# Attention scores as 64 by 64 products without zero blocks, keys scaled on ScalarE, query norms in three parts

## Chip, cores and metric

One core of a Trainium2 chip. The metric is the device time of one execution in microseconds (us). PE is TensorE, PEld its weight loads, DVE VectorE, ACT ScalarE, POOL GpSimd, SP SyncE.

## The reference

x is (32, 64, 256) in float32. Four layers follow one another: an attention with 16 query heads of 64 and one shared key and value head, with a learned null key; a second attention with decay; a mixture of 8 experts with two shared ones; a dense layer. The change touches the first, cut here to what matters:

```python
xn = ln(x, g_norm)
q = (xn @ Wq).reshape(b, n, HEADS, DIM_HEAD).transpose(0, 2, 1, 3)
kv = xn @ Wkv
k, v = (kv[..., :DIM_HEAD], kv[..., DIM_HEAD:])
k = jnp.concatenate([nk, k], axis=1)          # one null key: 65 keys
v = jnp.concatenate([nv, v], axis=1)
q = l2norm(q) * q_scale
k = l2norm(k) * k_scale
sim = jnp.einsum('bhid,bjd->bhij', q, k) * SCALE
sim = sim + attn_bias
attn = jax.nn.softmax(jnp.where(m, jnp.where(causal, neg, sim), neg), axis=-1)
out = jnp.einsum('bhij,bjd->bhid', attn, v)
```

## The kernel before

The 2048 tokens are 16 tiles of 128 rows, two batches of 64 tokens each. A software pipeline (`pipeline`, with a `body` for each engine) works in step i on several tiles at once: scores of tile i, the projection to queries, keys and values of tile i+1, the layer norm of tile i+2, the values and output of tiles i-1 and i-2, the second attention of tile i-3. Each engine's instructions stand in an order written out by hand, and semaphores join the engines. Steps 4 to 13 are a loop on the chip, those before and after are written out.

The order on PE in a step: output projection of tile i-2 (line 1331 and the helper lines 307 and 308); transpose of the normed keys (1336); transposes of the normed queries in two halves (1343); transposes of xn for the next tile (1349), which write the same PSUM bank 0 as the key transpose; a product of the second attention (1356); the scores (1365); its next product (1371); transposes of the probabilities (1381); the projection (helper lines 302 to 304) into banks 3, 2 and 1, each of which has to be free of scores first; values, and the rest.

The scores of before: for each pair of heads c and each batch b one product, with the two heads of 64 dimensions stacked to 128 rows. The stationary operand is 64 queries, `qT[:, c, b*S:(b+1)*S]`; the moving one is `kblk[:, b, :]`, 128 rows by 130 columns, in which each head's half of the rows holds the 65 keys in its own 65 columns and zeros in the other's. The two batches write partitions 0 to 63 and 64 to 127. A float32 product shows as two matmuls (passes) in the trace, so 16 products are 32.

Where `kblk` comes from: DVE copies the transposed keys out of PSUM (kT, line 959), POOL multiplies them by key and query scales into the two half blocks (kblk, line 530, two instructions), and PE waits for that. The normed keys kn2 (line 1041) are made on DVE just before the normed queries qn (line 1047, three instructions).

The norms: ACT squares the three banks of the projection (sq, line 671), DVE sums the squares (ss, line 1008) and clamps them (sc, line 1011) in two parts, one of the last bank's five columns and one of the other twelve (`NORM_PARTS`), POOL raises them to the power -0.5 (rn, line 551).

DVE's order around this in a step: qn, the kT copy, xn (line 963), the low half of the values (vblk_l, line 969, four instructions), layer norm statistics of an earlier tile (947 to 953), the low half of the transposed xn (xnT_l, line 976, which needs ACT's xnT_h of line 650), a product for the second attention (at, line 981), the addition of the bias to the scores (sim, line 988, three instructions, one per bank), the maximum (995), low halves (999, 1003), the sums of squares, the low half of the outputs (oT_l, line 1026), the softmax denominator (den, line 1029), the residual (1035), kn2.

Of the kernel before, what the change touches and what calls it, by code (L numbers as in the profile page):

```python
# [8 lines left out]
ALU = mybir.AluOpType  # L9
# [38 lines left out]
def adaln_attention_ffn(nc, a, out):  # L48
    ctx = ExitStack()
    with ctx:  # L50
# [39 lines left out]
        with ExitStack() as first:  # L90
# [35 lines left out]
            kT = s1('kT', [P, P])  # L126
            kblk = s1('kblk', [P, 2, 2 * NK])
# [97 lines left out]
        for n in '''ld_x0 ld_x1 ld_x2 ld_rows ld_qkv ld_q2 ld_out ld_att ld_mlp ld_cols ld_mask ld_late st_rel ld_bias ld_u ld_f st_out  # L225
# [5 lines left out]
                    kT_t kT kblk vblk qT_t qT sim_t biasm sim mx simc pe den rden pr  # L231
# [24 lines left out]
        NORM_PARTS = ((2 * QH, H + 1), (0, 2 * QH))  # L256
# [146 lines left out]
        def _(e):  # L403
# [19 lines left out]
            def constants():  # L423
# [11 lines left out]
                e.memset(kblk[:, :, :], 0.0).then_inc(sems['pc'], 1)  # L435
                e.wait_ge(sems['pc'], upto('pc'))
# [40 lines left out]
            def after_first_projection():  # L477
                e.wait_ge(sems['rn'], 2)
                e.wait_ge(sems['ln1_rs'], 2)
                e.wait_ge(sems['v_null'], 2)  # L480
                for r in range(2):
                    for b in range(2):
                        last = e.tensor_copy(kblk[r * DH:(r + 1) * DH, b, r * NK + S:r * NK + S + 1], colsc[r * DH:(r + 1) * DH, NKK:NKK + 1])
                last.then_inc(sems['p_tables'], 1)
# [34 lines left out]
            def body(i, par, live, part):  # L519
                if live(0):  # L520
                    e.wait_ge(sems['kT'], due(i + 1))
                    e.wait_ge(sems['sim_t'], due(NB3 * i))
                    e.wait_ge(sems['rn'], due(2 * (i + 1)))
# [4 lines left out]
                    for r in range(2):  # L528
# [18 lines left out]
                if live(1):  # L547
                    e.wait_ge(sems['qn'], due(NB3 * (i + 1)))
                    for n, (lo, hi) in enumerate(NORM_PARTS):
                        e.wait_ge(sems['ss_c'], due(2 * (i + 1) + n + 1))  # L550
# [31 lines left out]
        def _(e):  # L582
# [58 lines left out]
            def body(i, par, live, part):  # L641
                if live(0):
                    e.wait_ge(sems['sim_t'], due(NB3 * i))
# [22 lines left out]
                if live(1):  # L666
                    e.wait_ge(sems['ss'], due(2 * (i + 1)))
# [17 lines left out]
                if live(1):  # L685
# [4 lines left out]
                    last.then_inc(sems['v_h'], 1)  # L690
                if live(-2):
# [123 lines left out]
        def _(e):  # L815
# [139 lines left out]
            def body(i, par, live, part):  # L955
                if live(0):
                    e.wait_ge(sems['kT_t'], due(i + 1))
                    e.wait_ge(sems['kblk'], due(i))
                    e.tensor_copy(kT[:, :], bank[0][:, 0:P]).then_inc(sems['kT'], 1)
# [22 lines left out]
                if live(0):  # L982
                    e.wait_ge(sems['biasm'], due(i + 1))
                    e.wait_ge(sems['pe'], due(i))
                    for m, c in enumerate(BANKS3):
                        n = min(QH, H - QH * c)
                        e.wait_ge(sems['sim_t'], due(NB3 * i + m + 1))
                        e.tensor_tensor(sim[:, QH * c:QH * c + n, :], bank[1 + c][:, 0:n * NK].rearrange('p (h k) -> p h k', k=NK), biasm[:, QH * c:QH * c + n, :], ALU.add).then_inc(sems['sim'], 1)  # L988
# [16 lines left out]
                def sums(n):  # L1005
                    lo, hi = NORM_PARTS[n]
                    e.wait_ge(sems['sq'], due(NB3 * (i + 1) + (1, NB3)[n]))
                    e.reduce_sum(ss[:, lo:hi], sq[:, lo:hi, :], AX_X).then_inc(sems['ss'], 1)  # L1008
                    e.wait_ge(sems['ss'], due(2 * (i + 1) + n + 1))
                    e.wait_ge(sems['rn'], due(2 * (i + 1)))  # L1010
# [10 lines left out]
                if live(1):  # L1021
                    sums(1)
                if live(-1):
# [13 lines left out]
                if live(1):  # L1037
                    e.wait_ge(sems['rn'], due(2 * (i + 1) + 1))
                    e.wait_ge(sems['kT_t'], due(i + 1))
                    e.wait_ge(sems['v_h'], due(i + 2))  # L1040
                    e.tensor_scalar(kn2[:, :, :], bank[NB3][:, QB - 2 * DH:QB - DH].rearrange('p (o d) -> p o d', o=1).to_broadcast([P, 2, DH]), rn[:, H:H + 1], None, ALU.mult).then_inc(sems['kn2'], 1)
                    e.wait_ge(sems['qT_t'], due(2 * (i + 1)))
                    for c in BANKS3:
                        n = min(QH, H - QH * c)
                        if c < NB3 - 1:
                            e.wait_ge(sems['rn'], due(2 * (i + 2)))
# [214 lines left out]
        def _(e):  # L1261
# [61 lines left out]
            def body(i, par, live, part):  # L1323
# [21 lines left out]
                if live(1):  # L1345
                    e.wait_ge(sems['xn'], due(i + 2))
                    e.wait_ge(sems['kT'], due(i + 1))
                    for k in range(KD):
                        last = e.transpose(bank[0][:, k * P:(k + 1) * P], xn[:, k * P:(k + 1) * P], ident[:, :])
                    last.then_inc(sems['xnT'], 1)  # L1350
                at_step(after_xnT, i)
                if live(-3):
# [4 lines left out]
                    last.then_inc(sems['sc_t'], 1)  # L1357
                if live(0):
                    e.wait_ge(sems['kblk'], due(i + 1))
                    e.wait_ge(sems['vblk'], due(i + 1))  # L1360
                    for c in reversed(range(HP)):
                        if c % 4 == 3:
                            e.wait_ge(sems['qT'], due(2 * i + (1 if c > 4 else 2)))
                        for b in range(2):
# [320 lines left out]
```

## Time and profile before

| | us |
|---|---|
| median of three runs | 550.42 |
| lowest and highest | 544.74, 551.81 |
| the profiled execution, its own time | 552.52 |
| its span, first to last instruction | 550.7 |

| engine | busy us | share of the span |
|---|---|---|
| PE | 483.4 | 88% |
| PE weight load | 430.0 | 78% |
| DVE | 374.5 | 68% |
| POOL | 278.0 | 50% |
| ACT | 248.9 | 45% |

The profile is one execution. Matmuls are pipelined and their ends are modelled, so a busy PE is not one at its peak. An idle time is put down to the instruction whose signal came last before it ended. Up to about 50 us the kernel loads and prepares, then the attention steps run to about 290 us, and the router, the experts and the dense layer follow.

### The profile page before, as it was taken

How to read it: one execution, taken by the hardware profiler on the slowest of the kernel's cores; microseconds unless marked ns; L12 is line 12 of the kernel's file. 1: busy time of each engine (PE TensorE's matmuls, PEld its weight loads, DVE VectorE, ACT ScalarE, POOL GpSimd, SP SyncE). 2: the span in 40 equal slices, each digit the busy share in tenths (PEclk: the TensorE clock that was granted, in tenths of full speed). 3: DMA queues.
4: the chain of work that ended last, by engine and by line, in shares of the span. 5: the costliest groups of instructions: out<-in, count | busy, mean ns of one | idle time of the engine just before them, and what ended most of it. 6: DMA issues, size and time to landing. Idle time of an engine off the chain costs nothing.

```text
span 550.7 us, 10833 instructions
## 1 busy us (share of the span) xinstructions
PE 483.4 (88%) x3449; PEld 430.0 (78%) x3449; DVE 374.5 (68%) x943; ACT 248.9 (45%) x510; POOL 278.0 (50%) x265
## 2 busy tenths in 40 slices
PE   4856889999999999999998847689989669999997
PEld 1645778998888898999887736579989548898986
DVE  5767999999999999998857257167666434444522
ACT  3315565555545555646532112136665323444442
POOL 3857788787878788787613717500000434234100
PEclk9977999999999999999988968779999969999999
DMA  8360007355270901000101212255663212112111
GB/s 272 88 166 19 11 2 255 99 174 180 90 263 11 341 0 29 0 30 1 32 1 42 102 39 95 88 182 153 195 209 112 91 39 67 59 58 80 35 40 38
DMA packets 51613, 52.14 MB, mean 95 GB/s; under 512 B 6644, under 2 KB 49014, under 8 KB 51576
## 3 DMA queue, kind: packets, MB, share of 16 engines
q1 hardware_dynamic: 47956, 42.98, 24.8%
q0 software_dynamic: 3072, 8.39, 4.8%
q8 instruction: 21, 0.34, 0.3%
q10 hardware_dynamic: 548, 0.28, 0.2%
q14 instruction: 16, 0.13, 0.1%
HBM read 22.03 MB, written 29.62 MB: 94 GB/s over the span
## 4 chain that ended last, share of the span: by engine, by line
PE 42%; issue 20%; POOL 15%; DVE 10%; DMA 4%; ACT 4%; another core or an unknown queue 3%; SPq 1%; POOLq 1%; DVEq 0%; ACTq 0%
PE bank L302 7%; PE bank L304 6%; PE bank L303 6%; POOL biasm L512 5%; PE bank L307 4%; PE bank L308 3%; POOL rn L551 3%; PE bank L1636 3%; PE bank L1365 2%; POOL wu_l L516 2%; DMA slot_y<-yb 1%; POOL yg L573 1%; POOL pr L537 1%; POOL rs L555 1%
## 5 line engine op out<-in xcount | busy, mean ns | idle before, releaser
L573 POOL DMA_INDIRECT yg<-slot_y,yrow x32 | 34.3, 1071 | 125.5 <-DMA slot_y<-yb 80.0
L551 POOL TENSOR_TENSOR rn<-sc,half 128x5 f32<-128x5 f32 (+1 forms) x32 | 55.2, 1727 | 26.6 <-DVE sc L1011 26.6
L1248 DVE TENSOR_TENSOR hl<-hw,hh 128x512 fp32r<-128x512 f32 x32 | 22.2, 692 | 58.3 <-ACT hw L810 58.3
L808 ACT ACTIVATE hh<-bank,late 128x512 fp32r<-128x512 f32 x32 | 22.0, 689 | 54.7 <-PE bank L1636 42.2
L302 PE MATMUL bank<-wqkv_h,xnT_h 128*128 128x384 f32 x96 | 38.7, 403 | 5.1 <-DVE sim L988 5.1
L564 POOL DMA_INDIRECT slot_x<-xs,posi x32 | 31.4, 982 | 21.5 <-DVE posi L1110 12.3
L671 ACT ACTIVATE sq<-bank 128x384 f32<-128x384 f32 (+1 forms) x48 | 22.7, 474 | 39.2 <-PE bank L304 23.6
L546 POOL TENSOR_TENSOR sim<-sim,mx 128x1040 f32<-128x1040 f32 x16 | 31.3, 1956 | 16.8 <-DVE mx L995 16.4
L512 POOL TENSOR_TENSOR biasm<-bias,mneg 128x1040 f32<-128x1040 f32 x16 | 37.4, 2339 | 2.6 <-issue 2.6
L307 PE MATMUL bank<-wout_h,oT_h 128*128 128x256 f32 x128 | 33.9, 301 | 2.4 <-DVE oT_l L1026 2.4
L1365 PE MATMUL bank<-kblk,qT 128*64 128x130 f32 x512 | 32.4, 280 | 2.8 <-POOL kblk L530 1.7
L303 PE MATMUL bank<-wqkv_l,xnT_h 128*128 128x384 f32 x96 | 34.0, 354 | 0.0
L304 PE MATMUL bank<-wqkv_h,xnT_l 128*128 128x384 f32 x96 | 33.9, 353 | 0.0
L537 POOL TENSOR_TENSOR pr<-pe,rden 128x1024 f32<-128x1024 f32 x16 | 30.4, 1903 | 6.5 <-DVE rden L1032 4.6
L1365 PEld LDWEIGHTS bank<-kblk,qT 128*64 128x64 f32 x512 | 28.6, 139 | 6.0 <-ACT qT L646 3.5
L307 PE MATMUL bank<-w_h,hh 128*128 128x256 f32 x128 | 32.6, 287 | 0.0
L646 ACT ACTIVATE qT<-bank 128x512 f32<-128x512 f32 x32 | 17.5, 595 | 33.3 <-PE bank L1343 33.3
L308 PE MATMUL bank<-wout_l,oT_h 128*128 128x256 f32 x128 | 32.5, 290 | 0.0
L1008 DVE TENSOR_REDUCE ss<-sq 128x5 f32<-128x320 f32 (+1 forms) x32 | 23.0, 717 | 13.5 <-ACT sq L671 13.3
L308 PE MATMUL bank<-w_l,hh 128*128 128x256 f32 x128 | 32.0, 283 | 0.0
L302 PE MATMUL bank<-wu_h,bxT_h 128*128 x80 | 25.0, 313 | 3.7 <-DVE bxT_l L1197 3.7
L307 PEld LDWEIGHTS bank<-wout_h,oT_h 128*128 128x128 f32 x128 | 25.5, 199 | 2.9 <-issue 2.9
(311 smaller groups left out, 1594.4 us busy)
## 6 DMA issues: line engine op xcount, KB each, us to landing
slot_x<-zrow SPq DMA_DIRECT2D x4, 4352.0 KB, 14.4
xq<-slot_x SPq DMA_DIRECT2D x40, 128.0 KB, 2.1
slot_y<-yb SPq DMA_DIRECT2D x20, 256.0 KB, 2.3
fstage<-in_f_W SPq DMA_DIRECT2D x4, 512.0 KB, 4.5
out<-p_all SPq DMA_DIRECT2D x8, 256.0 KB, 2.1
xs<-in_x SPq DMA_DIRECT2D x1, 1536.0 KB, 9.4
raw_out<-in_c_Wout SPq DMA_DIRECT2D x1, 1024.0 KB, 8.7
stage<-in_m_wgate SPq DMA_DIRECT2D x8, 128.0 KB
```

Of the source, the lines that this page charges most:

```text
L302: e.matmul(dst, stat[0], mov[0], start=start, stop=False, **kw)
L303: e.matmul(dst, stat[0], mov[1], start=False, stop=False, **kw)
L304: return e.matmul(dst, stat[1], mov[0], start=False, stop=stop, **kw)
L307: e.matmul(dst, stationary, moving[0], start=start, stop=False, **kw)
L308: e.matmul(dst, stationary, moving[1], start=False, stop=False, **kw)
L512: e.tensor_tensor(biasm[:, :, :], bias[:, :, :], (mneg[:, i:i + 1, :] if isinstance(i, int) else mneg[:, bass.ds(i, 1), :]).to_broadcast([ ...
L537: e.tensor_tensor(pr[:, :].rearrange('p (h k) -> p h k', h=H), pe[:, :, 0:S], rden[:, :].rearrange('p (h o) -> p h o', o=1).to_broadcast([ ...
L546: e.tensor_tensor(sim[:, :, :], sim[:, :, :], mx[:, :].rearrange('p (h o) -> p h o', o=1).to_broadcast([P, H, NK]), ALU.subtract).then_inc ...
L551: e.tensor_tensor(rn[:, lo:hi], sc[:, lo:hi], half[:, lo:hi], ALU.pow).then_inc(sems['rn'], 1)
L564: e.indirect_dma_start(out=xdram.ap()[:, :], out_offset=bass.IndirectOffsetOnAxis(ap=posi[:, t, r:r + 1], axis=0), in_=xs[:, t, :], in_off ...
L573: e.indirect_dma_start(out=yg[:, g % 2, r, t, :], out_offset=None, in_=ydram.ap()[:, :], in_offset=bass.IndirectOffsetOnAxis(ap=yrow[:, g ...
L1365: last = e.matmul(bank[1 + c // PB][b * S:(b + 1) * S, c % PB * 2 * NK:(c % PB + 1) * 2 * NK], qT[:, c, b * S:(b + 1) * S], kblk[:, b, :], ...
```

## The change

Scores are one product for each head half r (rows 0 to 63 or 64 to 127 of the transposed queries and keys), head pair c and batch b: 64 rows, 64 queries, 65 keys. The key operand is `kh`, 128 rows by 2 batches by 65, both halves of the rows alike, without zero blocks. Even heads go to bank 2, odd heads to bank 1, and the last pair (c = 7) to bank 3, where its second half waits for its first (sc7). The additions of the bias follow that order: 2 heads, then 7 even ones, then 7 odd ones.

ACT makes `kh` in one copy with a scale, straight from the key transpose's bank, and makes kn2 behind the value copies. DVE loses both copies, POOL both kblk instructions and the zeroing at the start; the null key is written by one copy instead of four. The norms are in three parts of 5, 6 and 6 columns.

On PE the product of line 1356 stands ahead of the transposes of xn. The first of these transposes follows the waits for kh, vblk and half of the queries; the second stands behind the scores of pairs 7 (first half), 6, 5 and 4.

```diff
-        NORM_PARTS = ((2 * QH, H + 1), (0, 2 * QH))
+        NORM_PARTS = ((2 * QH, H + 1), (QH, 2 * QH), (0, QH))
+        LAST_PAIR = HP - 1
+
+        def score_place(r, c):
+            return (bank[3], r * NK) if c == LAST_PAIR else (bank[2 - r], c * NK)
+
+        def score_part(t, m):
+            return t[:, 2 * LAST_PAIR:H, :] if m == 0 else t[:, m - 1:2 * LAST_PAIR:2, :]
...
(POOL)
                 if live(0):
-                    e.wait_ge(sems['kT'], due(i + 1))
-                    e.wait_ge(sems['sim_t'], due(NB3 * i))
-                    e.wait_ge(sems['rn'], due(2 * (i + 1)))
+                    e.wait_ge(sems['rn'], due(NB3 * (i + 1)))
...
-                    for r in range(2):
-                        head = slice(r * DH, (r + 1) * DH)
-                        last = e.tensor_tensor(kblk[head, :, r * NK:r * NK + S], kT[head, :].rearrange('p (b s) -> p b s', b=2), colsc[head, KQS:KQS + 1].rearrange('p (o s) -> p o s', o=1).to_broadcast([DH, 2, S]), ALU.mult)
-                    last.then_inc(sems['kblk'], 1)
-                    e.wait_ge(sems['kblk'], due(i + 1))
...
(ACT)
                 if live(0):
-                    e.wait_ge(sems['sim_t'], due(NB3 * i))
+                    e.wait_ge(sems['kT_t'], due(i + 1))
+                    e.activation(kh[:, :, 0:S], bank[0][:, 0:P].rearrange('p (b s) -> p b s', b=2), ACT.Copy, scale=col(KQS)).then_inc(sems['kh'], 1)
...
                     last.then_inc(sems['v_h'], 1)
+                    e.wait_ge(sems['rn'], due(NB3 * (i + 1) + 1))
+                    e.wait_ge(sems['kT_t'], due(i + 1))
+                    e.activation(kn2[:, :, :], bank[NB3][:, QB - 2 * DH:QB - DH].rearrange('p (o d) -> p o d', o=1).to_broadcast([P, 2, DH]), ACT.Copy, scale=rn[:, H:H + 1]).then_inc(sems['kn2'], 1)
...
(DVE)
-                if live(0):
-                    e.wait_ge(sems['kT_t'], due(i + 1))
-                    e.wait_ge(sems['kblk'], due(i))
-                    e.tensor_copy(kT[:, :], bank[0][:, 0:P]).then_inc(sems['kT'], 1)
...
-                        e.tensor_tensor(sim[:, QH * c:QH * c + n, :], bank[1 + c][:, 0:n * NK].rearrange('p (h k) -> p h k', k=NK), biasm[:, QH * c:QH * c + n, :], ALU.add).then_inc(sems['sim'], 1)
+                        e.tensor_tensor(score_part(sim, m), score_bank(m), score_part(biasm, m), ALU.add).then_inc(sems['sim'], 1)
...
                 if live(1):
                     sums(1)
+                    sums(2)
...
-                    e.tensor_scalar(kn2[:, :, :], bank[NB3][:, QB - 2 * DH:QB - DH].rearrange('p (o d) -> p o d', o=1).to_broadcast([P, 2, DH]), rn[:, H:H + 1], None, ALU.mult).then_inc(sems['kn2'], 1)
+                    e.wait_ge(sems['kn2'], due(i + 2))
...
(PE)
+                def score(r, c):
+                    dst, lo = score_place(r, c)
+                    head = slice(r * DH, (r + 1) * DH)
+                    for b in range(2):
+                        last = e.matmul(dst[b * S:(b + 1) * S, lo:lo + NK], qT[head, c, b * S:(b + 1) * S], kh[head, b, :], start=True, stop=True)
+                    return last
+
+                def xn_transpose(k):
+                    if live(1):
+                        e.wait_ge(sems['xn'], due(i + 2))
+                        e.wait_ge(sems['kh'], due(i + 1))
+                        ins = e.transpose(bank[0][:, k * P:(k + 1) * P], xn[:, k * P:(k + 1) * P], ident[:, :])
+                        if k == KD - 1:
+                            ins.then_inc(sems['xnT'], 1)
                 if live(0):
-                    e.wait_ge(sems['kblk'], due(i + 1))
+                    e.wait_ge(sems['kh'], due(i + 1))
                     e.wait_ge(sems['vblk'], due(i + 1))
-                    for c in reversed(range(HP)):
-                        if c % 4 == 3:
-                            e.wait_ge(sems['qT'], due(2 * i + (1 if c > 4 else 2)))
-                        for b in range(2):
-                            last = e.matmul(bank[1 + c // PB][b * S:(b + 1) * S, c % PB * 2 * NK:(c % PB + 1) * 2 * NK], qT[:, c, b * S:(b + 1) * S], kblk[:, b, :], start=True, stop=True)
-                        if c % PB == 0:
-                            last.then_inc(sems['sim_t'], 1)
+                    e.wait_ge(sems['qT'], due(2 * i + 1))
+                xn_transpose(0)
+                if live(0):
+                    score(0, LAST_PAIR).then_inc(sems['sc7'], 1)
+                    for c in (6, 5, 4):
+                        for r in (1, 0):
+                            score(r, c)
+                    e.wait_ge(sems['sc7'], due(i + 1))
+                    e.wait_ge(sems['qT'], due(2 * i + 2))
+                xn_transpose(1)
+                at_step(after_xnT, i)
+                if live(0):
+                    score(1, LAST_PAIR).then_inc(sems['sim_t'], 1)
+                    for c in (3, 2, 1, 0):
+                        for r in range(2):
+                            last = score(r, c)
+                            if c == 0:
+                                last.then_inc(sems['sim_t'], 1)
```

## Rows read from the trace of the kernel before

**Rows 1.** The page's first part: busy us, share of the span, instructions.
```profile
PE 483.4 (88%) x3449; PEld 430.0 (78%) x3449; DVE 374.5 (68%) x943; ACT 248.9 (45%) x510; POOL 278.0 (50%) x265
```
**Rows 2.** Stretch of one step: PE, PEld, DVE, ACT, POOL busy (count), PEclk, DMA share, GB/s.
```profile
199.50:214.90 15.40, 15.21 (x127) 13.91 (x126) 14.21 (x38) 8.73 (x20) 13.17 (x12) 1.00 0.10 26
```
**Rows 3.** Chain that ended last: start us, us, piece; scores of tiles 2 and 15.
```profile
64.18 1.99 PE bank L1365 x32
...
264.45 2.00 PE bank L1365 x32
```
**Rows 4.** Timeline of DVE, 184 to 216: start us, us, engine, instruction, [idle before <-releaser].
```profile
200.32 0.34 DVE L1041 TENSOR_SCALAR kn<-bank,rn 128x128 f32<-128x128 f32 x1
200.58 1.34 DVE L1047 TENSOR_TENSOR qn<-bank,rn 128x256 f32<-128x256 f32 x3
201.84 0.28 DVE L959 COPY kT<-bank 128x128 f32<-128x128 f32 x1
202.04 0.40 DVE L963 TENSOR_SCALAR xn<-xs,mv,rs 128x256 f32 x1
202.36 0.92 DVE L969 TENSOR_TENSOR vblk_l<-bank,vblk_h 64x64 fp32r<-64x64 f32 x4
...
204.17 0.41 DVE L976 TENSOR_TENSOR xnT_l<-bank,xnT_h 128x256 fp32r<-128x256 f32 x1
...
209.16 0.48 DVE L1008 TENSOR_REDUCE ss<-sq 128x5 f32<-128x320 f32 x1
...
211.40 0.95 DVE L1008 TENSOR_REDUCE ss<-sq 128x12 f32<-128x768 f32 x1 [0.77 <-ACT sq L671]
...
212.47 1.40 DVE L1026 SCALAR_TENSOR_TENSOR oT_l<-bank,colsc,oT_h 128x512 fp32r<-128x512 f32 x2
...
215.67 0.34 DVE L1041 TENSOR_SCALAR kn<-bank,rn 128x128 f32<-128x128 f32 x1
215.93 0.41 DVE L1047 TENSOR_TENSOR qn<-bank,rn 128x256 f32<-128x256 f32 x1
```
**Rows 5.** Timeline of PE, 180 to 215, same columns.
```profile
188.16 1.99 PE L1365 MATMUL bank<-kblk,qT 128*64 128x130 f32 x32 [0.19 <-POOL kblk L530]
...
201.51 1.12 PE L1343 MATMUL bank<-ident,qn 128*128 128x128 f32 x8
202.50 0.44 PE L1349 MATMUL bank<-ident,xn 128*128 128x128 f32 x2
...
203.51 1.99 PE L1365 MATMUL bank<-kblk,qT 128*64 128x130 f32 x32
205.44 0.71 PE L1371 MATMUL bank<-at,zn 128*128 128x128 f32 x4
...
210.68 0.39 PE L302 MATMUL bank<-pT_h,vblk_h 128*128 128x512 f32 x1
```
**Rows 6.** Timeline of POOL, 184 to 216.
```profile
202.52 0.85 POOL L530 TENSOR_TENSOR kblk<-kT,colsc 64x128 f32<-64x128 f32 x2 [0.23 <-POOL biasm L512]
...
212.64 2.28 POOL L551 TENSOR_TENSOR rn<-sc,half 128x12 f32<-128x12 f32 x1 [1.55 <-DVE sc L1011]
```
**Rows 7.** Timeline of ACT, 184 to 216.
```profile
203.18 0.39 ACT L650 ACTIVATE xnT_h<-bank 128x256 fp32r<-128x256 f32 x1
...
212.83 1.06 ACT L684 ACTIVATE pe<-sim 128x1040 f32<-128x1040 f32 x1
213.79 0.89 ACT L689 ACTIVATE vblk_h<-bank 64x64 fp32r<-64x64 f32 x4
```
**Rows 8.** Timelines of PE in short windows: score passes, a float32 product, smallest products.
```profile
203.51 0.33 PE L1365 MATMUL bank<-kblk,qT 128*64 128x130 f32 x2
203.51 0.44 PE L1365 MATMUL bank<-kblk,qT 128*64 128x130 f32 x4
...
197.42 1.05 PE L1424 MATMUL bank<-znT,mqk 128*128 128x128 f32 x8
...
267.88 0.94 PE L1492 MATMUL bank<-late 64*2 64x8 f32 x32
```

More of the change, by code:

```diff
@@ L125, in adaln_attention_ffn @@
             qT = s1('qT', [P, HP, P])
-            kT = s1('kT', [P, P])
-            kblk = s1('kblk', [P, 2, 2 * NK])
+            kh = s1('kh', [P, 2, NK])
             vblk_h = s1('vblk_h', [P, 2, 2, P], F32R)
@@ L230, in adaln_attention_ffn @@
                     mv1 ln1_ve ln1_rs xn xnT xnT_h xnT_l qkv sq ss ss_c rn qn kn2 v_h
-                    kT_t kT kblk vblk qT_t qT sim_t biasm sim mx simc pe den rden pr
+                    kT_t kh sc7 vblk qT_t qT sim_t biasm sim mx simc pe den rden pr
                     pT_t pT_h pT_l av_t oT_h oT_l wo_t mv2 ln2_ve ln2_rs zn
@@ L255, in adaln_attention_ffn, with score_bank @@
         BANKS3 = tuple(reversed(range(NB3)))
-        NORM_PARTS = ((2 * QH, H + 1), (0, 2 * QH))
+        NORM_PARTS = ((2 * QH, H + 1), (QH, 2 * QH), (0, QH))
[4 more added lines that the diff above has]
+            return t[:, 2 * LAST_PAIR:H, :] if m == 0 else t[:, m - 1:2 * LAST_PAIR:2, :]
+        def score_bank(m):
+            n = (2, LAST_PAIR, LAST_PAIR)[m]
+            return bank[3 - m][:, 0:n * NK].rearrange('p (h k) -> p h k', k=NK)
         FIRST_I, LAST_I = (-2, NT + 2)
@@ L477, in after_first_projection @@
             def after_first_projection():
-                e.wait_ge(sems['rn'], 2)
+                e.wait_ge(sems['rn'], NB3)
                 e.wait_ge(sems['ln1_rs'], 2)
                 e.wait_ge(sems['v_null'], 2)
-                for r in range(2):
-                    for b in range(2):
-                        last = e.tensor_copy(kblk[r * DH:(r + 1) * DH, b, r * NK + S:r * NK + S + 1], colsc[r * DH:(r + 1) * DH, NKK:NKK + 1])
-                last.then_inc(sems['p_tables'], 1)
+                e.tensor_copy(kh[:, :, S], colsc[:, NKK:NKK + 1].to_broadcast([P, 2])).then_inc(sems['p_tables'], 1)
                 e.wait_ge(sems['p_tables'], upto('p_tables'))
@@ L984, in body @@
                     e.wait_ge(sems['pe'], due(i))
-                    for m, c in enumerate(BANKS3):
-                        n = min(QH, H - QH * c)
+                    for m in range(NB3):
                         e.wait_ge(sems['sim_t'], due(NB3 * i + m + 1))
-                        e.tensor_tensor(sim[:, QH * c:QH * c + n, :], bank[1 + c][:, 0:n * NK].rearrange('p (h k) -> p h k', k=NK), biasm[:, QH * c:QH * c + n, :], ALU.add).then_inc(sems['sim'], 1)
+                        e.tensor_tensor(score_part(sim, m), score_bank(m), score_part(biasm, m), ALU.add).then_inc(sems['sim'], 1)
                 if live(-2):
@@ L1344, in body @@
                         last.then_inc(sems['qT_t'], 1)
[L1345 to L1351, printed above, removed]
                 if live(-3):
```

22 lines of the change are left out of this document (7 added, 15 removed).

## The prediction

> **What bounds the kernel now.** I read the busy shares first [rows 1]: PE 88%, DVE 68% of the span. These are means over stages, so the next view is the stretches of one attention step [rows 2]: in 15.40 us PE is busy 15.21, DVE 14.21, POOL 13.17, at a granted clock of 1.00. Two engines are nearly full there and neither is full alone. The change lies wholly in these steps. The chain rows of the scores give their number and length [rows 3]: from 64.18 to 264.45 there are thirteen steps, (264.45 - 64.18) / 13 = 15.41 us each. Everything after 270 us (router, experts, last layer) is untouched.
>
> Next, which wait closes the loop from one step to the next. In the steady step I count from the start of the query scaling on DVE, line 1047, at 200.58; this is t = 0, and the next one is at 215.93, t = 15.35 [rows 4]. DVE has one real wait in that step, 0.77 us at the sum of squares (211.40), for the last square on ACT. Going round: query scaling on DVE, query transposes on PE (201.51), scores (203.51), probability transposes, projection (over when the value product starts at 210.68), square on ACT, sum on DVE, and from there DVE runs without a gap to the next query scaling. So the loop runs through both engines: shortening only one stretch pays if that stretch lies on it [rows 4, 5].
>
> Before the scores PE waits a little: at 188.16 the row shows 0.19 us for kblk of POOL, and in the step shown the scores start 0.14 us after POOL's kblk has ended (202.52 + 0.85 = 203.37) [rows 5, 6].
>
> **What the change does to the loop, part by part.** I split the period at xnT_l (line 976), which in the step shown starts at 204.17, t = 3.59. Before: 3.59 us up to it, 11.76 after it.
>
> *After xnT_l.* (a) kn2 goes to ACT: kn2 held DVE from 200.32 to 200.58, so 0.26 less [rows 4]. On ACT it stands behind the exponential and the value copies; the exponential ends at 212.83 + 1.06 = 213.89, the four 64x64 copies took 0.89, and a 128x128 copy costs less than the 0.39 of xnT_h's 128x256, so kn2 is ready near 215.2, before 215.67 when DVE asks for it [rows 7]. If that cover went, up to 0.39 would be added. (b) The norms come in three parts. The sum over five heads took 0.48, over twelve 0.95 [rows 4], so six take about 0.55 (estimate on that line). The clamp behind a sum adds 0.12 (211.40 to 212.47 less 0.95). The second of three sums now fits into the 0.77 us wait, and the third has only 384 columns to do once the last square is there; in DVE's total, one part of 1.07 becomes two of 0.67, +0.27. POOL's power of twelve columns took 2.28; two of six do not end later, and POOL has room. (c) The wait of 0.77 goes: with the delay found below, DVE comes to the sum later than the square. (d) The three score additions have the same 1040 columns in the same number of instructions; nothing. Together 11.76 - 0.26 + 0.27 - 0.77 = 11.00.
>
> *Up to xnT_l.* The kT copy leaves DVE (201.84 to the next start at 202.04, 0.20 less), so vblk_l ends at t = 2.70 - 0.20 = 2.50 instead of 2.70 (202.36 + 0.92 = 203.28) [rows 4]. The scaled keys now come from ACT, a copy of under 0.39 us behind the key transpose, while PE still transposes queries: hidden, and POOL's two kblk instructions (0.85) and their wait go. But the xn transposes (202.50, before the scores today [rows 5]) move behind the wait for vblk and behind half of the scores, and xnT_l needs them. That is the price:
> - PE resumes after vblk. Today 0.14 us passes from the last releaser to the first matmul; behind the vblk wait there now stand three more (qT, xn, kh). Bounds: 0.13, if they are free, and 0.5, if each costs that again. I take 0.3, the middle: t = 2.80.
> - First xn transpose 0.11, then the array changes from full matrices to 64 by 64 tiles. At the other end of the scores today a change shows: last pass at 205.50 - 0.27 = 205.23, next matmul 205.44, which is 0.21 where 0.11 is usual [rows 5, 8], so 0.10 each. Scores start at t = 3.01.
> - The cost of the scores. A pass of a plain 128-column float32 product takes (1.05 - 0.275) / 7 = 0.111 us, and each score product runs two passes of 130 columns [rows 8]. Yet the score rows grow by 0.11 per two passes (x2 in 0.33, x4 in 0.44), so the two batches, in different columns of the array, run at once. New: 64 passes of 65 columns, 0.057 each (half of 0.111, rounded up). Whether the two head halves (rows of the array) also run at once, no row shows. Bounds: all four at once, 0.114 per head pair, 0.91 us per step; columns only, 1.82 us, against 1.77 today (16 times 0.111). I take four at once, as the rows show no loss between the two halves that do differ today. First half of the scores (busiest quarter: four products) 0.46, so with the change back to full matrices 3.57.
> - The wait sc7: the first pair ends at 3.01 + 0.07 + 0.27 = 3.35, and again several waits stand in a row, 0.3 (0.13 to 0.5): second xn transpose at t = 3.65. Here the sequence of waits ends later than the scores.
> - Result 0.27, xnT_h 0.39, hand-overs 0.06: xnT_l at t = 4.37 instead of 3.59. DVE comes to it at 2.50 + 0.89 = 3.39, so it now idles 0.98 here.
>
> The trace has smaller products too. The 32 smallest products (8 columns) start (0.94 - 0.17) / 31 = 0.025 us apart [rows 8]. The Trainium skill, "TensorEngine Tiling (Array Packing)", Instruction Overhead, says each matmul carries about 60 cycles, so small ones gain nothing more from packing. By it the first half would take 28 times 0.025 = 0.70 instead of 0.46, and the second transpose would start at 3.81: 0.16 more a step, 2 us in all, inside the forecast's own span.
>
> *The sum.* 4.37 + 11.00 = 15.37 us per step, against 15.35: +0.02, 13 steps, +0.3 us. The few steps before 64 us have no steady loop (cold clock, a bias table from a DMA) and the same trade; I count nothing. Profiled, the kernel took 552.52 us with a span of 550.7; the median of the runs shown is 550.42, and the sum goes on that: 550.7 us. The gain on three engines is real and is given back at one new wait. With both rows of waits at 0.13 (then the scores end last, xnT_l at 4.12) the step is 15.12, minus 3.0 us in all; at 0.5 it is 15.77, plus 5.5: 547 to 556.
>
> **Rivals.**
> 1. *Two at once, not four:* the head halves take turns, or a product's second pass must start before the next product may. Either way a product takes 0.057, the first half 14 times that, 0.80, and the second transpose starts at 3.01 + 0.80 + 0.10 = 3.91 instead of 3.65: +0.26 a step, 554. For it: no row proves the other. Against the first: the halves go to different banks and read different rows. Against the second: the first two passes of today's scores lie within 0.33 us of 203.51 though one alone lasts about 0.3 (0.275 in the plain product), so the second starts at once and not 0.111 later [rows 8]. By the Trainium skill, "TensorE: Matmul & The Clock Gate", What overlaps and what doesn't, matmuls start and end strictly in program order. If the two passes of one product follow each other in the program, rows 8 speak against that page between column halves.
> 2. *Faster, DVE full:* the new wait at xnT_l vanishes and DVE's own work is the bound, 15.35 - 0.77 - 0.20 - 0.26 + 0.27 = 14.39 a step, -0.96 times 13: 538. Against: even at the low bounds DVE waits 0.7 there. It needs waits and scores cheaper than any bound here.
> 3. *Slower, the array empties at each change of head half.* Place: the 16 blocks of scores in a step. At 0.10 each (today's price of a change) the first half takes 0.80 + 0.7, the second 1.03 + 0.9; xnT_l comes 0.86 later, and the additions of banks 2 and 1 wait another 0.84: +1.7 a step, 573. It decides against the change from about 0.05 per block on. For it: the 0.10 at the ends. Against: a change of column half costs nothing today.
>
> **How the numbers follow.** My forecast 0.58; two at once 0.18; DVE full 0.10; emptying 0.14. The first two lie within 2%, about what a measurement of this kernel can tell from no change (539.4 to 561.4): same 0.76. Faster by more 0.10, slower by more 0.14. The likeliest case alone spans 547 to 556; the range leaves out case 3 and little else: from case 2's 538 to 561, a little over case 1 with the high bounds of the waits (554 + 5.5).
>
> **What would show it.** Right: in a steady step the scores take about 1.6 us from the first xn transpose to the last start; DVE's wait moves from the sum (0.77) to xnT_l (about 1.0, released by ACT); kn2 and kh on ACT wait for nobody; step 15.1 to 15.8. Wrong: DVE without a gap of over 0.3 at xnT_l (case 2); score passes 0.2 apart where the head half changes (case 3); PE, not DVE, setting the query transposes.

## The result and the profile after

The changed kernel took 553.91 us (median of 15 runs, 552.52 to 554.70), the kernel before beside it 546.53 (median of 15, 544.74 to 551.81); the ratio is 1.0104, 95% interval [1.0073, 1.0135]. In a later series with both (experiment 8) it was 553.73 against 550.63, ratio 1.0060 [1.0028, 1.0093]. The kernel before comes mostly in two groups, at about 545 and at about 551 us, while all 25 runs of the changed kernel lie between 551.78 and 555.40, so the ratio moves with the share of each group; the steady attention steps, which the change touches, repeat to 0.02 us in two traces of each kernel (experiments 8 and 11), so from here on they are compared step by step. Below stand the page's busy shares, then two neighbouring steps as stretches (columns as in [rows 2]), of the changed kernel.

```profile
span 551.5 us, 11864 instructions
PE 478.5 (87%) x3961; PEld 425.8 (77%) x3961; DVE 373.3 (68%) x943; ACT 260.6 (47%) x542; POOL 268.4 (49%) x245
```
```profile
171.07:186.81 15.74, 14.88 (x159) 13.53 (x159) 14.19 (x38) 9.24 (x21) 12.80 (x10) 1.00 0.53 173
186.81:202.55 15.74, 14.71 (x159) 13.44 (x158) 14.12 (x39) 9.06 (x21) 10.93 (x9) 1.00 0.40 135
```

In [rows 2] a step held 15.21 us of PE and 14.21 of DVE in 15.40. Now PE has 0.3 to 0.5 less to do, DVE about as much, and the step is longer: neither engine became fuller, a wait grew. The timeline of PE of the changed kernel (start us, us, engine, instruction, idle before and its releaser) gives the scores of tiles 2 and 15 first, then one steady step:

```profile
63.55 0.68 PE L1350 MATMUL bank<-kh,qT 64*64 64x65 f32 x28
...
266.98 1.25 PE L1350 MATMUL bank<-kh,qT 64*64 64x65 f32 x64
```
```profile
189.86 0.30 PE L1357 MATMUL bank<-ident,xn 128*128 128x128 f32 x1 [0.55 <-ACT qT L645]
190.09 0.68 PE L1350 MATMUL bank<-kh,qT 64*64 64x65 f32 x28
190.70 0.33 PE L1357 MATMUL bank<-ident,xn 128*128 128x128 f32 x1
190.96 0.80 PE L1350 MATMUL bank<-kh,qT 64*64 64x65 f32 x36
192.24 0.71 PE L1384 MATMUL bank<-at,zn 128*128 128x128 f32 x4 [0.48 <-DVE at L979]
```

(266.98 - 63.55) / 13 = 15.65 us a step, against 15.41 [rows 3]: 0.24 more, 3.2 us in 13 steps. In the profiled executions 0.6 is won ahead of tile 2 (63.55 against 64.18) and 1.8 behind tile 15 (551.5 - 266.98 = 284.5 against 550.7 - 264.45 = 286.3), so the spans differ by only 0.8; whether that comes of the change is not shown, since the stretches outside the steps also vary between traces of one kernel (experiments 8 and 11). The same step on DVE:

```profile
186.81 1.34 DVE L1041 TENSOR_TENSOR qn<-bank,rn 128x256 f32<-128x256 f32 x3
188.07 0.50 DVE L961 TENSOR_SCALAR xn<-xs,mv,rs 128x256 f32 x1
188.50 0.92 DVE L967 TENSOR_TENSOR vblk_l<-bank,vblk_h 64x64 fp32r<-64x64 f32 x4
...
191.56 0.42 DVE L974 TENSOR_TENSOR xnT_l<-bank,xnT_h 128x256 fp32r<-128x256 f32 x1 [1.18 <-ACT xnT_h L649]
...
197.91 0.55 DVE L1005 TENSOR_REDUCE ss<-sq 128x6 f32<-128x384 f32 x1
...
198.60 0.55 DVE L1005 TENSOR_REDUCE ss<-sq 128x6 f32<-128x384 f32 x1
...
202.55 0.88 DVE L1041 TENSOR_TENSOR qn<-bank,rn 128x256 f32<-128x256 f32 x2
```

The wait of 0.77 at the sums [rows 4] is gone, and one of 1.18 stands at xnT_l, as the prediction had it in kind. xnT_l starts at t = 191.56 - 186.81 = 4.75 (4.60 in the next step); from there to the next qn it is 202.55 - 191.56 = 10.99. What ACT and POOL do beside it:

```profile
187.99 0.37 ACT L642 ACTIVATE kh<-bank,colsc 128x128 f32<-128x128 f32 x1 [1.48 <-PE bank L1330]
...
191.15 0.38 ACT L649 ACTIVATE xnT_h<-bank 128x256 fp32r<-128x256 f32 x1 [1.62 <-PE bank L1357]
...
201.50 0.37 ACT L692 ACTIVATE kn<-bank,rn 128x128 f32<-128x128 f32 x1
```
```profile
186.20 2.22 POOL L517 TENSOR_TENSOR biasm<-bias,mneg 128x1040 f32<-128x1040 f32 x1
```

kh is ready at 188.36 and kn2 at 201.87, both before they are wanted.

### The profile page after: what moved, and what is told of

Its sections match the earlier page's. It is cut to its first block, busy times and chain, and to the rows that moved or that the text cites. A ratio compares the mean times of both kernels' runs of the same rounds, so it can differ in the third digit from the quotient of the medians.

```text
span 551.5 us, 11864 instructions
## 1 busy us (share of the span) xinstructions
PE 478.5 (87%) x3961; PEld 425.8 (77%) x3961; DVE 373.3 (68%) x943; ACT 260.6 (47%) x542; POOL 268.4 (49%) x245
## 4 chain that ended last, share of the span: by engine, by line
PE 57%; DVE 16%; issue 7%; ACT 6%; another core or an unknown queue 5%; POOL 2%; DMA 2%; SPq 1%; DVEq 0%; ACTq 0%; POOLq 0%
PE bank L312 9%; PE bank L313 8%; PE bank L314 8%; PE bank L317 5%; PE bank L318 5%; PE bank L1649 3%; PE bank L1394 2%; PE bank L1350 2%; PE bank L1384 2%; DVE den L1027 2%; PE bank L1357 2%; PE bank L1437 2%; PE bank L1337 1%; PE bank L1325 1%
## 5 line engine op out<-in xcount | busy, mean ns | idle before, releaser
L549 POOL TENSOR_TENSOR rn<-sc,half 128x6 f32<-128x6 f32 (+1 forms) x48 | 60.7, 1276 | 9.2 <-DVE sc L1008 9.1
L517 POOL TENSOR_TENSOR biasm<-bias,mneg 128x1040 f32<-128x1040 f32 x16 | 35.6, 2226 | 4.0 <-DMA bias<-rel_scratch 4.0
L1005 DVE TENSOR_REDUCE ss<-sq 128x6 f32<-128x384 f32 (+1 forms) x48 | 25.3, 528 | 2.3 <-ACT sq L670 2.1
L317 PEld LDWEIGHTS bank<-w_h,hh 128*128 128x128 f32 x128 | 24.3, 190 | 2.3 <-issue 1.5
L318 PEld LDWEIGHTS bank<-wout_l,oT_h 128*128 128x128 f32 x128 | 25.1, 196 | 0.0
L1024 DVE SCALAR_TENSOR_TENSOR oT_l<-bank,colsc,oT_h 128x512 fp32r<-128x512 f32 x32 | 22.6, 744 | 3.8 <-ACT oT_h L679 3.8
```

The source lines that it names most:

```text
L317: e.matmul(dst, stationary, moving[0], start=start, stop=False, **kw)
L318: e.matmul(dst, stationary, moving[1], start=False, stop=False, **kw)
L517: e.tensor_tensor(biasm[:, :, :], bias[:, :, :], (mneg[:, i:i + 1, :] if isinstance(i, int) else mneg[:, bass.ds(i, 1), :]).to_broadcast([ ...
L549: e.tensor_tensor(rn[:, lo:hi], sc[:, lo:hi], half[:, lo:hi], ALU.pow).then_inc(sems['rn'], 1)
```

## The experiments

My theory after the comparison: the two xn transposes, moved behind the vblk wait, give back what the other parts gain; the price is a row of waits on PE, dearer than I took it. The rivals: PE as a whole sets the step, or the scores themselves are slow. A step in the table is the mean of the steady ones late in the loop, six to ten of them (qn to qn; two neighbours often differ by 0.2 to 0.3). t counts from qn, as in the prediction.

| kernel | step us | xnT_l at t | median us (runs) | ratio to before, 95% |
|---|---|---|---|---|
| before | 15.37 | 3.59 | 546.53 to 551.53 | 1 |
| changed (8: once more) | 15.62 (15.62) | 4.67 (4.67) | 553.91 (553.73) | 1.0104 (1.0060 [1.0028, 1.0093]) |
| 1 xn transposes early | 14.92 | 3.44 | 542.74 (4) | 0.9842 [0.9825, 0.9858] |
| 2 fewer waits | 15.54 | 4.59 | 551.98 (10) | 1.0026 [0.9995, 1.0056] |
| 3 kn2 on DVE | 15.77 | 4.61 | 557.45 (10) | 1.0108 [1.0065, 1.0150] |
| 4 norms without scores | 15.14 | 3.64 | 546.99 (4) | 0.9920 [0.9904, 0.9937] |
| 5 four more waits | 15.57 | 4.62 | 556.33 (1) | |
| 6 head halves apart | 15.70 | 4.74 | 553.71 (1) | |
| 7 early, one row | 14.89 | 3.39 | 547.64 (10) | 0.9939 [0.9891, 0.9987] |
| 9 vblk wait last | 15.32 | 4.37 | 548.95 (10) | 0.9989 [0.9940, 1.0038] |
| 10 norms in two parts | 16.13 | 5.24 | 563.93 (1) | |
| 11 before again | 15.37 | 3.59 | 551.81 (1) | |
| 12 two parts, bias early | 17.1 | 5.24 | 570.24 (4) | 1.0366 [1.0300, 1.0431] |

**1. The moved transposes.**

```diff
                         last.then_inc(sems['qT_t'], 1)
+                if live(1):
+                    e.wait_ge(sems['xn'], due(i + 2))
+                    e.wait_ge(sems['kh'], due(i + 1))
+                    for k in range(KD):
+                        last = e.transpose(bank[0][:, k * P:(k + 1) * P], xn[:, k * P:(k + 1) * P], ident[:, :])
+                    last.then_inc(sems['xnT'], 1)
...
+                def carry_waits(n):
+                    if live(-3):
+                        e.transpose(bank[5][:, n * P:(n + 1) * P], ident[:, :], ident[:, :])
...
-                xn_transpose(0)
-                if live(0):
+                    carry_waits(0)
...
-                xn_transpose(1)
...
+                    carry_waits(1)
```

> The changed kernel, with one part undone: both xn transposes stand again right behind the query transposes, ahead of the scores; in their old place behind the vblk wait two transposes of the identity, which nobody reads, carry the waits. Theory (the moved xn transposes are what gives the gain back): xnT_l comes at t = 3.6 again instead of 4.7, the 1.1 us wait of DVE there goes, a step takes 3.6 + 11.0 = 14.6 to 14.8 instead of 15.65, in all 10 to 13 us less than the changed kernel, near 542. Rival (the scores themselves or PE as a whole set the step): 15.2 to 15.6 a step, at most 6 us less.

DVE's timeline and a step's stretch in this kernel:

```profile
180.51 1.34 DVE L1041 TENSOR_TENSOR qn<-bank,rn 128x256 f32<-128x256 f32 x3
...
183.99 0.41 DVE L974 TENSOR_TENSOR xnT_l<-bank,xnT_h 128x256 fp32r<-128x256 f32 x1
184.32 0.28 DVE L979 SCALAR_TENSOR_TENSOR at<-bank,decay 128x128 f32<-128x128 f32 x1
184.85 1.55 DVE L985 TENSOR_TENSOR sim<-bank,biasm 128x130 f32<-128x130 f32 x3 [0.24 <-PE bank L1357]
```
```profile
180.00:195.00 15.00, 14.88 (x161) 13.68 (x161) 14.15 (x39) 8.64 (x21) 10.95 (x9) 1.00 0.51 170
```

The wait at xnT_l is gone, the step is 0.70 shorter, and the kernel 1.6% faster than before in the medians: the place of the transposes is the cause, and the rival's 15.2 to 15.6 falls. In the traces the thirteen steps, from the scores of tile 2 to those of tile 15, take 196.0 us instead of 203.4 (and 200.3 before); the rest of the 8.8 us to the kernel before lies outside them. The step is 14.92 and not 14.6, since 11.0 behind xnT_l no longer holds (195.52 - 183.99 = 11.53): PE is busy 14.88 of 15.00, and DVE waits 0.24 for scores that still stand behind vblk.

**2, 5 and 9. The row of waits.** Experiment 2 drops three waits that an earlier one covers:

```diff
                 def xn_transpose(k):
                     if live(1):
-                        e.wait_ge(sems['xn'], due(i + 2))
-                        e.wait_ge(sems['kh'], due(i + 1))
+                        if k == 0:
+                            e.wait_ge(sems['xn'], due(i + 2))
...
```

> The changed kernel without the three waits in the rows behind vblk and sc7 that an earlier wait already covers (kh twice, xn once). Theory (each further wait in a row costs PE about 0.1 us on the loop): the first transpose comes 0.1 earlier and the second up to 0.2 more, so a step takes 15.35 to 15.55 instead of 15.65, 1.3 to 3.9 us less in all. Rival (the rows of waits are hidden behind something else): 15.65, no change.

One wait less in the first row brought the first transpose 0.11 closer to vblk_l (0.33 instead of 0.44), xnT_l 0.08 earlier and the step 0.08; the two less in the second row brought nothing (0.87 instead of 0.84 from the first transpose to the second). So the first row counts, and the second transpose is bound by the scores ahead of it. Experiment 5 was to double the row:

```diff
                     e.wait_ge(sems['vblk'], due(i + 1))
+                    for _ in range(4):
+                        e.wait_ge(sems['kh'], due(i + 1))
                     e.wait_ge(sems['qT'], due(2 * i + 1))
```

> The changed kernel with four more waits on kh, long fulfilled, in the row behind the vblk wait and ahead of the first xn transpose. Theory (each wait of the row costs PE about 0.1 us on the loop): the first xn transpose starts 0.84 instead of 0.44 us behind vblk_l, xnT_l comes at t = 5.0 to 5.15 instead of 4.6 to 4.75, and a step takes 16.0 instead of 15.62. Rival (fulfilled waits are free, and the 0.44 is the way of one signal): 15.6.

15.57, no slower; but it doesn't tell the two apart. In the records of PE's sequencer most of the repeated waits stand ahead of the vblk wait or are joined with it (entries at t = 1.58, 1.69 and 1.79), where PE is working anyway. Behind the release there are as many entries as in the changed kernel. That pointed to the order, and experiment 9 puts vblk (and sc7 in the second row) last. It does not keep all waits, as its expectation has it: the three repeated ones that experiment 2 drops are gone here too, so what the order alone does shows only against experiment 2.

```diff
                 if live(0):
-                    e.wait_ge(sems['kh'], due(i + 1))
+                    e.wait_ge(sems['qT'], due(2 * i + 1))
                     e.wait_ge(sems['vblk'], due(i + 1))
-                    e.wait_ge(sems['qT'], due(2 * i + 1))
...
```

(The waits for xn and kh stand ahead of this, and no longer in the function of the transpose, which ran them twice.)

> The changed kernel with the same waits in another order: in the row ahead of the first xn transpose xn, kh and qT come first and vblk last; in the row ahead of the second one qT first and sc7 last. Theory (what costs is not the number of waits but what PE's sequencer still has to do behind the one that it is held at: in the changed kernel it is released 0.04 us after vblk_l and then takes 0.37 for the thresholds and waits of qT, xn and kh): the first xn transpose comes 0.3 earlier, xnT_l at t = 4.2 to 4.45 instead of 4.6 to 4.75, a step takes 15.3 instead of 15.62, 4 us less in all. Rival (the order of waits makes no difference, as four more of them made none): 15.6.

The chain of the changed kernel, in order of time, and under it that of experiment 9, from the query copies to the scores:

```profile
188.94 0.59 ACT qT L645
189.53 0.33 issue
189.86 0.30 PE bank L1357
```
```profile
188.35 0.59 ACT qT L645
188.94 0.02 issue
188.97 0.30 PE bank L1355
```

The 0.33 in which PE waits for nothing that the profile shows is gone (the chain puts the release down to qT; the wait there is for the first half of qT, long there, and the last signal was vblk's, at 189.42). In the records of the changed kernel PE's sequencer has vblk at t = 2.65 and then takes entries at 2.75, 2.85 and 2.94 before it loads the weights at 3.02; in experiment 9 vblk is at 2.64 and the weights at 2.71. xnT_l comes 0.30 earlier, the step is 15.32, and the median lies 4.8 us under that of experiment 8, of which the thirteen steps give 2.9 (200.5 instead of 203.4). From experiment 2 to experiment 9, the order alone, the transpose comes 0.18 closer to vblk_l (0.15 instead of 0.33, two entries less behind vblk), and the step is 0.22 shorter. The mechanism is shown for this row: a fulfilled wait with its threshold costs about 0.1 us where it stands behind the one at which PE is held, and nothing ahead of it. The row of waits is thus 0.30 of the 0.70 that experiment 1 won back, 0.08 by one wait less and 0.22 by the order; the other 0.40, by difference, is the place behind vblk and half of the scores.

**3 and 4. The parts on DVE.** Experiment 3 puts kn2 back on DVE, ahead of qn:

```diff
+                    e.tensor_scalar(kn2[:, :, :], bank[NB3][:, QB - 2 * DH:QB - DH].rearrange('p (o d) -> p o d', o=1).to_broadcast([P, 2, DH]), rn[:, H:H + 1], None, ALU.mult).then_inc(sems['kn2'], 1)
...
```

> The changed kernel with kn2 back on DVE ahead of the query scaling. Theory (DVE from xnT_l to the next query scaling is on the loop without a gap): 0.26 us more a step, 15.9, 3.4 us more in all, 557. Rival (kn2 was hidden either way): no change, 554.

DVE's timeline in this kernel:

```profile
188.75 0.34 DVE L1036 TENSOR_SCALAR kn<-bank,rn 128x128 f32<-128x128 f32 x1
189.00 1.34 DVE L1041 TENSOR_TENSOR qn<-bank,rn 128x256 f32<-128x256 f32 x3
190.26 0.40 DVE L958 TENSOR_SCALAR xn<-xs,mv,rs 128x256 f32 x1
```

0.15 a step instead of 0.26: kn2 takes its 0.25 on DVE, but xn then takes 0.40 and not 0.41 to 0.52 (why, see experiments 10 and 12). DVE behind xnT_l is on the loop. That the median is at the forecast's 557 is luck: thirteen steps at 0.15 give 2.0 us, and one of the first took 17.10, with a stretch of it at 1.2 GHz. Experiment 4 is the kernel before with kn2 on ACT and three norm parts, the other edits left out:

```diff
-        NORM_PARTS = ((2 * QH, H + 1), (0, 2 * QH))
+        NORM_PARTS = ((2 * QH, H + 1), (QH, 2 * QH), (0, QH))
...
```

> The kernel before with two parts of the change alone, kn2 on ACT and the norms in three parts; scores, keys and xn transposes as before. Theory (the split at xnT_l): 3.59 + 11.00 = 14.6 a step if DVE alone set it, but PE is busy 15.2 of 15.4 there and holds it near 14.9: 5 to 7 us less than the kernel before. Rival (PE is the bound already, the DVE wait is only its echo): 15.3 to 15.4, within 2 us of the kernel before.

The stretch of one step in this kernel, columns as in [rows 2]:

```profile
166.00:181.14 15.14, 15.01 (x127) 13.91 (x126) 14.31 (x39) 9.00 (x21) 13.52 (x12) 1.00 0.35 115
```

0.23 a step, 4.5 us in the medians: more than the rival, and half of the 0.47 a step that the theory put. PE is busy 15.01 of 15.14 and leaves it little more. So this part alone gives half of the 0.45 a step that experiment 1 has over the kernel before; the scores alone were not run.

**6. Four at once.**

```diff
-                    for c in (6, 5, 4):
-                        for r in (1, 0):
+                    for r in (1, 0):
+                        for c in (6, 5, 4):
...
```

> The changed kernel with its score products in another order: within each half first all products of one head half, then all of the other, instead of by turns. Theory (four 64 by 64 tiles run at once only where neighbours in the program use different quarters of the array): two at once remain, the starts of the second half of the scores spread over 1.03 us instead of 0.58 and of the first over 0.8 instead of 0.46, xnT_l comes 0.3 later, 15.9 to 16.0 a step. Rival (the array takes whatever is free, in any order): 15.6, the same spans.

Three windows on PE of the changed kernel, each a little longer than the last, show how the passes of one block start; under them the two blocks of experiment 6:

```profile
190.09 0.35 PE L1350 MATMUL bank<-kh,qT 64*64 64x65 f32 x8
190.09 0.40 PE L1350 MATMUL bank<-kh,qT 64*64 64x65 f32 x12
190.09 0.46 PE L1350 MATMUL bank<-kh,qT 64*64 64x65 f32 x16
```
```profile
191.57 0.76 PE L1350 MATMUL bank<-kh,qT 64*64 64x65 f32 x28
...
192.52 0.99 PE L1350 MATMUL bank<-kh,qT 64*64 64x65 f32 x36
```

Four passes more take 0.058 us: four tiles run at once. In the other order the blocks take 0.76 and 0.99 instead of 0.68 and 0.80, and the step 15.70: neither the 15.9 to 16.0 of strict turns nor the 15.62 of a free choice. In the records the passes of its blocks start partly two and partly four per 0.058 us; what decides between the two is not shown.

**7. One row less.** Experiment 1 with all scores in one piece and pair 7's second product last, the additions in the order of banks 2, 1, 3:

```diff
-                    for m in range(NB3):
-                        e.wait_ge(sems['sim_t'], due(NB3 * i + m + 1))
+                    for j, m in enumerate((1, 2, 0)):
+                        e.wait_ge(sems['sim_t'], due(NB3 * i + j + 1))
...
```

> Experiment 1 (xn transposes early) with the scores in one piece: the first product of the last pair, then all other pairs, and its second product last, so that the wait sc7 has nothing to wait for; the score additions take bank 2, bank 1 and bank 3 in this order, and the projection waits for all three. Theory (in experiment 1 PE and DVE are both nearly full, PE at 14.9 of 14.9): PE saves the 0.25 to 0.3 us it loses between the halves, DVE does not wait for scores (0.25), a step takes 14.65 to 14.8, 540 to 541 us in all. Rival (DVE's own row of work is the bound): 14.9 again, 542 to 543.

14.89, so the rival holds for the step: nothing won over experiment 1. Its time does not fit the rival's 542 to 543: the median is 4.9 us above that of experiment 1, and the runs spread from 542.53 (mean granted clock 0.956) to 551.20 (0.935). In the traces 1.2 us of the difference lie in the thirteen steps (197.3 against 196.0 us; one xn took 2.09 there), the rest outside them.

**10 and 12. The norms' parts, and what holds xn.** Experiment 10 has the queries' norms in one part, with the counts of the semaphores kept:

```diff
-        NORM_PARTS = ((2 * QH, H + 1), (QH, 2 * QH), (0, QH))
+        NORM_PARTS = ((2 * QH, H + 1, 1), (0, 2 * QH, 3))
...
```

> The changed kernel with the norms of the queries in one part again (two parts with the key's), everything else as changed. Theory (terms b and c of the sum): DVE has one sum of 0.95 and one clamp instead of two of 0.55 and two clamps, 0.27 less, but waits for the last square, which ends about 0.25 after DVE comes to the first of the two sums: 15.6 a step, as before. Rival (POOL's one power of 2.28 us instead of two of 1.3 comes too late for the query scaling): DVE waits for POOL ahead of it, 15.7 to 16.

16.13, slower than either forecast (two earlier steps, of 17.54 and 17.74, which hold a stretch at 1.2 GHz each, are not in this mean). DVE and POOL in this kernel:

```profile
195.07 1.34 DVE L1040 TENSOR_TENSOR qn<-bank,rn 128x256 f32<-128x256 f32 x3
196.33 1.03 DVE L961 TENSOR_SCALAR xn<-xs,mv,rs 128x256 f32 x1
```
```profile
194.99 2.21 POOL L517 TENSOR_TENSOR biasm<-bias,mneg 128x1040 f32<-128x1040 f32 x1
```

qn waits for nobody, but xn, 0.40 where it is free, takes 1.03. It ends at 197.36, and biasm at 197.20. In all steps of this trace in which xn is long it ends 0.15 us behind biasm, and so in the changed kernel (188.57 against 188.42 above). Experiment 12 takes biasm away from there:

```diff
+                if live(1) and live(0):
+                    mask_bias(i + 1)
                 if live(0):
                     e.wait_ge(sems['mx'], due(i + 1))
...
-                if live(1) and live(0):
-                    mask_bias(i + 1)
...
```

> Experiment 10 (norms in two parts, a step of 16.13) with one more edit: POOL's bias addition (biasm, 2.2 us) stands ahead of its subtraction of the maximum, where POOL waits, and no longer behind the powers. Theory (what made experiment 10 slow is neither the sum nor the power itself: biasm ends later behind the one power of 2.28 us, and xn on DVE can't end before 0.15 us after biasm ends, so it took 1.04 instead of 0.40 us): xn takes 0.40 in every step and a step 15.45 to 15.55, 8 us less than experiment 10. Rival (the query scaling or the row ahead of the scores is late for another reason): xn may be short, but the step stays at 16.1; second rival (biasm now delays the subtraction, the exponential and with it the sum behind it): 15.8 to 16.1, with DVE waiting at den.

DVE, POOL and most of the step before (17.36 of its 17.70 us), in this kernel:

```profile
198.17 1.08 DVE L961 TENSOR_SCALAR xn<-xs,mv,rs 128x256 f32 x1
```
```profile
197.20 1.90 POOL L535 TENSOR_TENSOR pr<-pe,rden 128x1024 f32<-128x1024 f32 x1 [0.31 <-POOL rs L555]
```
```profile
179.55:196.91 17.36, 15.92 (x154) 14.53 (x153) 14.01 (x35) 8.79 (x20) 12.21 (x8) 0.90 0.58 192
```

My time was wrong, since POOL's next instruction, pr, moved into biasm's place; but the reading is firmer for it. Now pr ends at 199.10 and xn at 199.25, 0.15 behind it again, in all but one of the steps (in that one, at 80.83, xn began 0.10 us ahead of pr and took 0.40): xn waits for the POOL instruction beside it, biasm there and pr here. So the third part is worth 0.5 a step, and not by DVE's sum, as I had costed it: two powers of 1.31, the first begun earlier, let biasm start earlier (0.61 ahead of qn in the changed kernel, 186.20 against 186.81; 0.08 ahead of it in experiment 10, 194.99 against 195.07). Every second step of experiment 12 is 1.2 us longer still, at a granted clock of 0.90 (a stretch of it ran at 1.2 GHz). PE stands idle 1.0 to 1.1 us ahead of the first xn transpose in each of its steady steps; but so it does in experiment 10, whose steps from 130 us on keep 1.00, so why the clock fell is not shown.

**8 and 11. The measure.**

> The changed kernel unaltered, as the measure for the others of this call: a step of 15.6, in all 552.5 to 554.7. The kernel before has been at 544.7 to 546.5 and at 549 to 552.7 in its runs so far; if that spread is the granted clock behind the loop (router and experts) and not the steps, the ratio to it moves between 1.003 and 1.013 with the share of its runs at either level, while the steps stay at 15.4 and 15.6.

> The kernel before unaltered, for a second trace of it: its runs lie at 544.6 to 546.5 and at 549 to 552.7, its first trace at 552.5. If this one comes at the lower level, theory: its steps are again 15.37 and the 5 to 6 us are in the stretch behind the last attention step, where the granted clock falls to the lower level for some stretches (in the first trace 34 us of it between 280 and 370). Rival: the steps themselves differ.

The scores of tiles 2 and 15 in both, experiment 8 first:

```profile
64.87 0.68 PE L1350 MATMUL bank<-kh,qT 64*64 64x65 f32 x28
...
268.29 1.25 PE L1350 MATMUL bank<-kh,qT 64*64 64x65 f32 x64
```
```profile
63.55 1.99 PE L1365 MATMUL bank<-kblk,qT 128*64 128x130 f32 x32 [0.52 <-POOL kblk L530]
...
263.79 1.99 PE L1365 MATMUL bank<-kblk,qT 128*64 128x130 f32 x32
```

The steady steps repeat to 0.02 us in both, and the thirteen take 203.42 us (203.43 in the first trace) against 200.24 (200.27): the 3.2 us repeat. The second trace of the kernel before came at its upper level too (551.81), so the theory on its lower level was not put to the test. In its unprofiled runs the level goes with the mean granted clock over the whole span: 544.74 at 0.959, 547.05 at 0.953, 552.37 at 0.941. A trace of another kernel shows where such a difference can lie: experiment 9's profiled execution took 546.72 us though its thirteen steps are as long as those of before (200.5). Behind the start of the scores of tile 15, the kernel before and under it experiment 9 (columns as in [rows 2]):

```profile
264.45:550.70 286.25, 245.69 (x1620) 218.55 (x1619) 143.31 (x349) 112.77 (x214) 78.46 (x73) 0.92 0.27 84
```
```profile
265.23:544.90 279.67, 241.69 (x1652) 215.19 (x1651) 143.03 (x349) 112.75 (x214) 77.94 (x73) 0.93 0.27 87
```

That is 6.6 us less behind the steps, at a slightly higher clock, where the whole spans differ by 5.8 (550.7 against 544.9). It speaks for the stretch behind the steps in the kernel before as well, but no trace shows that kernel at its lower level.

## Why the prediction was right, and where it was not

The forecast was 550.7 and the same within 2%; measured were 553.9 and a ratio of 1.006 to 1.010, inside the range and the class. The forecast put +0.02 a step; the steps measured +0.24, 3.2 us in thirteen. That the time came out as near as 3.2 us is in part luck: the sum stood on 550.42 for the kernel before, whose medians later were 546.53 to 551.53. Against the median beside it the change cost 7.4 us in the first series and 3.1 in experiment 8, where the sum said 0.3; what goes beyond the steps goes with the lower group of the kernel before, and why the changed kernel has none is open.

- *Behind xnT_l, 11.00.* Measured 10.99. Term (c) holds as put. Term (a) is nearer 0.2 than 0.26: with kn2 back on DVE it is 11.16 (experiment 3) against 10.95 in the mean. Term (b), +0.27 for the third part on DVE, is there on DVE; that POOL with two powers only "does not end later" missed that it ends earlier, and that xn depends on it (experiments 10 and 12).
- *Scores, four at once.* Shown (0.058 for four passes); the first half's last start came 0.46 behind its first, as forecast. Rival 1 and rival 3 fall. So does the first half of 0.70 that the prediction worked out by the Trainium skill, "TensorEngine Tiling (Array Packing)", Instruction Overhead: here a pass starts every 0.0145 us on the mean (0.058 / 4).
- *The place of the new wait* is right: DVE idles 1.18 at xnT_l (forecast 0.98), released by ACT.
- *The second row of waits* was put at 0.3, ending later than the scores. It is the other way round: the scores set the second transpose, 0.61 behind their start (190.70 - 190.09) where the rows put 0.64, and two waits less changed nothing (experiment 2). The size was right by luck.
- *The terms that were mis-sized.* The first row of waits: 0.44 from the end of vblk_l (189.42) to the transpose (189.86), put at 0.3 for PE to resume; experiments 2 and 9 show that 0.3 of it is avoidable. The end of vblk_l: t = 2.61 and 2.54, put at 2.50, since xn took 0.50 and 0.44 instead of 0.40. From the second transpose to xnT_h: 191.15 - 190.70 = 0.45 (0.36 in the next step), put at 0.33. Together 0.38 in this step and 0.23 in the next: xnT_l at 4.75 and 4.60 instead of 4.37.
- *The first steps of the thirteen*, taken as steady: those of tiles 3 and 4 were 16.07 and 16.23 against 15.50 and 15.60 before; xn took 1.03 and 0.70 there, held by biasm. That is 1.2 of the 3.2 us.
- *Rival 2 (DVE full, 14.39)* falls: DVE waits 1.1 to 1.2 at xnT_l. Without the moved transposes the step is 14.92, with PE busy 14.88 of 15.00, so there too PE is fuller than DVE.

## What to carry to other kernels

When work is moved behind a wait, cost the whole row of waits on that queue, and write the wait that comes last as the last one. What a change gains on three engines can be lost at one new wait: undo the moved step alone before the idea is given up (here 7.4 us in the thirteen steps, between the changed kernel and experiment 1). Where a VectorE instruction without PSUM operands grows, look at what GpSimd runs beside it.

## What the runs showed of the hardware that was not expected

- xn on DVE (SBUF to SBUF, 128x256 float32, 0.40 us when free) that starts while biasm or pr runs on POOL does not end before 0.15 us behind it: 0.50, 1.03 and 1.08 above, and 2.09 in experiment 7 (there xn began 0.03 us ahead of pr). The Trainium skill, "SBUF — State Buffer", SBUF: two separate sides, describes it: VectorE in its two-port mode and GpSimd share a pair of ports as an exclusive lock, and the later one is blocked for the whole instruction. The trace agrees, with 0.15 us from the end of the one to the end of the other; which mode xn runs in no run shows. The clamp sc, also SBUF to SBUF, took 0.78 instead of 0.17 beside POOL's subtraction in several steps of experiment 12 (at 207.69, for one); vblk_l, which reads PSUM, took 0.92 in all of these steps.
- A fulfilled wait with its threshold cost PE about 0.1 us behind the wait that it was held at, and nothing ahead of it (0.33 against 0.02 of issue).
- 64 by 64 products of all four quarters of the array run at once, 0.058 us for four passes of 65 columns, and more slowly where the program keeps the head halves apart (0.76 instead of 0.68 for 28 passes).
